# Spreading two loads over attention's steps, reordering the seam with two banks of values on ScalarE, and adding the router's tiles on GpSimd

**Profile.** One profiled execution on the slowest core, in us unless ns is written; L12 is line 12 of the kernel. 1 busy time (PEld: TensorE's weight loads), 2 busy tenths in 40 slices (PEclk: granted clock), 3 DMA queues, 4 the chain that ended last, 5 costly groups with the idle time before them and its releaser, 6 DMA issues.

```text
span 4918.8 us, 167454 instructions
## 1 busy us (share of the span) xinstructions
PE 4399.6 (89%) x69572; PEld 3527.6 (72%) x69572; DVE 3684.5 (75%) x8857; ACT 2131.2 (43%) x3774; POOL 949.7 (19%) x1221
## 2 busy tenths in 40 slices
PE   7999799999988999999889999999898999999687
PEld 5777577777776777777767777777677777777465
DVE  7888677777767777777777777777778777777456
ACT  3333344444444444444444444444444434444333
POOL 4444111111111111111111111111111111111355
PEclk9999799999999999999989999999999999999799
DMA  2222211111111111111211111111122222222253
GB/s 66 69 69 72 60 46 46 46 46 46 46 52 49 42 49 46 46 45 46 52 38 37 43 51 49 47 49 49 26 63 56 58 62 62 54 62 70 58 145 90
DMA packets 401315, 271.04 MB, mean 55 GB/s; under 512 B 20381, under 2 KB 382613, under 8 KB 400629
## 3 DMA queue, kind: packets, MB, share of 16 engines
q1 hardware_dynamic: 380149, 194.00, 14.6%
q10 hardware_dynamic: 20480, 67.13, 5.6%
HBM read 125.01 MB, written 68.94 MB: 39 GB/s over the span
## 4 chain that ended last, share of the span: by engine, by line
PE 56%; DVE 19%; ACT 10%; issue 9%; SPq 2%; DMA 1%; POOL 1%; ACTq 1%; DVEq 0%; POOLq 0%
PE ps L547 11%; PE ps L599 6%; PE ps L624 6%; PE ps L611 5%; PE ps L497 5%; PE ps L583 5%; PE ps L529 4%; DVE Vd L1113 4%; ACT qf L846 3%; PE ps L563 3%; ACT kT L856 2%; PE ps L442 2%; PE ps L752 2%; PE ps L471 2%; DVE QC L1136 1%
## 5 line engine op out<-in xcount | busy, mean ns | idle before, releaser
L1155 DVE TENSOR_REDUCE mx<-ps 128x8 f32<-128x512 f32 x640 | 439.2, 686 | 494.2 <-PE ps L599 446.7
L547 PE MATMUL ps<-QA,RA 128*128 128x32 bf16 x8192 | 676.6, 177 | 73.1 <-ACT relT L883 24.1
L547 PEld LDWEIGHTS ps<-QA,RA 128*128 128x128 bf16 x8192 | 628.7, 96 | 106.9 <-issue 42.4
L547 PE MATMUL ps<-QC,RC 128*128 128x32 bf16 x8192 | 670.7, 177 | 8.1 <-issue 8.1
L547 PE MATMUL ps<-QA,RB 128*128 128x32 bf16 x8192 | 670.9, 177 | 3.8 <-issue 3.7
L547 PEld LDWEIGHTS ps<-QA,RB 128*128 128x128 bf16 x8192 | 630.1, 96 | 12.4 <-issue 11.0
L547 PEld LDWEIGHTS ps<-QC,RC 128*128 128x128 bf16 x8192 | 627.8, 96 | 5.1 <-issue 5.1
L1411 POOL TENSOR_SCALAR rstd<-mv 128x4 f32<-128x4 f32 x320 | 84.4, 264 | 2782.1 <-DVE mv L1041 2536.9
L923 ACT ACTIVATE PT<-ps 128x512 f32<-128x512 f32 x640 | 381.4, 596 | 518.8 <-PE ps L611 518.6
L624 PE MATMUL ps<-Vd,PT 128*64 128x66 f32 (+1 forms) x10240 | 448.2, 232 | 25.6 <-DVE osb L1172 23.2
L1159 DVE TENSOR_TENSOR S<-ps,mx 128x512 f32<-128x512 f32 x640 | 442.5, 691 | 21.9
(11 more groups left out here) (176 smaller groups left out, 9268.7 us busy)
## 6 DMA issues: line engine op xcount, KB each, us to landing
xs<-a_scr SPq DMA_DIRECT2D x64, 512.0 KB, 6.3
xr<-a_scr SPq DMA_DIRECT2D x64, 512.0 KB, 6.5
a_scr<-xr SPq DMA_DIRECT2D x48, 512.0 KB
t_scr<-xr SPq DMA_DIRECT2D x32, 512.0 KB, 4.0
QC<-QA ACTq DMA_DIRECT2D x64, 256.0 KB, 3.7
QA<-QA ACTq DMA_DIRECT2D x64, 256.0 KB, 3.4
QC<-kE ACTq DMA_DIRECT2D x64, 256.0 KB, 3.6
QA<-kE ACTq DMA_DIRECT2D x64, 256.0 KB, 5.2
```

Of the source, the lines that this page charges most:

```text
L547: last = nc.tensor.matmul(dst, r[:, hp, 2 * (WIN - 1 - t):2 * (2 * WIN - 1 - t)], q[:, hp // 2, hp % 2, t, :], start=i == 0, stop=i == 2, ...
L1155: own.made(nc.vector.tensor_reduce(mx[:, n % 2, :], bank, AX_X, ALU.max))
```

**Starting point.**

| what | value |
|---|---|
| median of 3 runs | 4918.0 us |
| the profiled execution's own time | 4920.59 us |
| its span | 4918.8 us |
| TensorE busy | 4399.6 us (89%) |
| VectorE busy | 3684.5 us (75%) |
| ScalarE busy | 2131.2 us (43%) |
| GpSimd busy | 949.7 us (19%) |
| share of the chain that ended last | PE 56%, DVE 19%, ACT 10%, issue 9% |

**Reference program.**

```python
def reference(x, ...):
    x = x + _L0_conv_ref(_gn(x), ...)          # 8 heads of 16, windows of 64
    t = _to_tokens(x)
    t = t + _L1_attn_ref(_ln_t(t), ...)        # 4 layers of helper()
    t = t + _L1_ffn_ref(_ln_t(t), ...)         # top 2 of 8 experts, chosen per image
    return _from_tokens(t, x)

def _swin(x, ...):                             # 8 heads of 32, windows of 64
    q, k, v = split(x @ Wqkv.T)
    content = einsum('bhwtd,bhwsd->bhwts', q + rcb, k) * DKEY ** (-0.5)
    rel_logits = einsum('bhwtd,hpd->bhwtp', q + rpb, pos @ Wrel.T)
    attn = softmax(content + _rel_shift(rel_logits))
    return einsum('bhwts,bhwsd->bhwtd', attn, v) @ Wout.T + bout

def helper(x, i):
    x = x + _swin(_ln(x), ...)
    h = relu(_dwconv(_ln(x) @ W1[i].T + b1[i], Wdw[i], bdw[i]))
    return x + h @ W2[i].T + b2[i]

def _L1_ffn_ref(x, ...):
    logits = mean(x, axis=1) @ Wr + br
    ...
```

**Modification.** It moves three kinds of work. The loads of `xs` are issued by halves when the scores of attention's steps 2 and 4 are ready, and in the first three layers those of `xr` at 9 and 11, where they were issued as soon as their buffers were free. At a layer's end the next layer's start weights are loaded ahead of them. In the seam, jobs Q4, Q5 and R0 stand earlier, the last bank-1 part (p3 with its two DMAs) moves from attention's step 0 into the seam, and ScalarE alone evicts the values' banks 6 and 7 that it shared with VectorE. The router's 8 tiles of an image are added on GpSimd, and TensorE multiplies one sum by ones.

```diff
-               "P3 H2 V2 V3 H3 P4 V4 V5 H4 V6 V7 H5 M0 M1 H6 H7 Y0 Q4 Q5 Y1 Q6 M2 Q7 M3 Y2 B0 B1 B2 B3 F0 R0 p0 F1 R1 "
-               "p1 Y3 R2 p2 F2 R3 F3 R4")
+               "P3 H2 V2 V3 H3 P4 V4 V5 H4 V6 V7 H5 M0 M1 H6 H7 Q4 Q5 Y0 Y1 Q6 M2 Q7 R0 M3 Y2 B0 B1 B2 B3 "
+               "p0 F0 R1 p1 Y3 F1 R2 p2 F2 R3 p3 F3 R4")
...
+V_DVE = 6
 PARTS_AT = 0
-PARTS_DONE = 3
+PARTS_DONE = 4
...
+        usums = work[:, 1, 0:2 * BLK].rearrange("p (i x) -> p i x", i=2)
...
                 if k == NB:
                     pe.wait_ge(v_act.sem, v_act.at(it, NW // 4))
-                    pe.wait_ge(v_dve.sem, v_dve.at(it, NW // 4))
+                    pe.wait_ge(v_dve.sem, v_dve.of(it, lt, V_DVE))
...
             if job == "R":
                 if k == 0:
+                    pe.wait_ge(q_taken.sem, q_taken.of(it, lt, CH * NB - 1))
+                if k == 1:
                     pe.wait_ge(q_taken.sem, q_taken.of(it, lt, CH * NB))
                     pe.wait_ge(k_taken.sem, k_taken.of(it, lt, CH * NB))
...
         def pe_usum(pe, p):
-            pe.wait_ge(u_ready.sem, u_ready.at(p, NB))
             for i in range(2):
-                for n in range(8):
-                    last = nc.tensor.matmul(ps[0][:, 2 * i:2 * i + 2], xr[:, 8 * i + n, :], ones[:, 0:2],
-                                            start=n == 0, stop=n == 7, skip_group_check=True)
-                last.then_inc(usum_ready.sem, 1)
+                pe.wait_ge(u_added.sem, u_added.at(p, i + 1))
+                nc.tensor.matmul(ps[0][:, 2 * i:2 * i + 2], usums[:, i, 0:C], ones[:, 0:2],
+                                 start=True, stop=True, skip_group_check=True).then_inc(usum_ready.sem, 1)
...
             if job == "V":
                 act.wait_ge(v_ready.sem, v_ready.at(it, k + 1))
-                for h2 in range(2):
-                    dst, src = v_views(lt, k, 0, h2)
-                    last = nc.scalar.activation(dst, src, ACT.Copy)
+                for w2 in range(1 if lt is None or k < V_DVE else 2):
+                    for h2 in range(2):
+                        dst, src = v_views(lt, k, w2, h2)
+                        last = nc.scalar.activation(dst, src, ACT.Copy)
                 last.then_inc(v_act.sem, 1)
...
-            if job == "p" and k == 1:
-                act_parts(act, lt, 1, 0)
+            if job == "p" and k in (1, 3):
+                act_parts(act, lt, 1, k // 2)
...
-                if lt is not None and n == PARTS_AT:
-                    act_parts(act, lt, 1, 1)
...
-            if job == "V":
+            if job == "V" and (lt is None or k < V_DVE):
                 dve.wait_ge(v_ready.sem, v_ready.at(it, k + 1))
...
+        def pool_usum(pool, own, p):
+            for i in range(2):
+                pool.wait_ge(u_ready.sem, u_ready.at(p, 2 * i + 2))
+                a, b = [xr[:, 8 * i + 4 * h:8 * i + 4 * h + 4, :].rearrange("p n c -> p (n c)") for h in range(2)]
+                own.made(nc.gpsimd.tensor_tensor(usums[:, i, :], a, b, ALU.add))
+                own.wait()
+                own.made(nc.gpsimd.tensor_tensor(usums[:, i, 0:2 * C], usums[:, i, 0:2 * C], usums[:, i, 2 * C:], ALU.add))
+                own.wait()
+                nc.gpsimd.tensor_tensor(usums[:, i, 0:C], usums[:, i, 0:C], usums[:, i, C:2 * C], ALU.add).then_inc(u_added.sem, 1)
...
+        XS_AT = (2, 4)
+        XR_AT = (9, 11)
+
+        def sp_load_at(sp, dst, done, at, it, src, row0, step):
+            for i in range(2):
+                sp.wait_ge(s_ready.sem, s_ready.at(it, at[i]))
+                apart(sp)
+                sp.dma_start(dst[:, i * 8:(i + 1) * 8, :], tile_rows(src, row0 + i * step)).then_inc(done.sem, 16)
...
                         lt = l * pairs + b
                         sp.wait_ge(xn_ready.sem, xn_ready.at(lt, NB))
                         apart(sp)
-                        sp_load(sp, a_scr, (b + 1) * (2 * ROWS) + par * SHIFT, ROWS)
+                        sp_load_at(sp, xs, x_in, XS_AT, lt + pairs, a_scr, (b + 1) * (2 * ROWS) + par * SHIFT, ROWS)
                         sp.wait_ge(stored_a, pairs * 32 + lt * 96)
                         apart(sp)
-                        sp_load_xr(sp, a_scr, b * (2 * ROWS) + par * SHIFT, ROWS)
+                        sp_load_at(sp, xr, xr_in, XR_AT, lt + pairs, a_scr, b * (2 * ROWS) + par * SHIFT, ROWS)
...
                     sp.wait_ge(stored_a, pairs * 32 + lt * 96)
-                    sp_load_xr(sp, a_scr, (pairs - 1) * (2 * ROWS) + par * SHIFT, ROWS)
...
-                    sp_load(sp, a_scr, (1 - par) * SHIFT, ROWS)
                     load_start(l + 1)
+                    sp_load_at(sp, xs, x_in, XS_AT, it, a_scr, (1 - par) * SHIFT, ROWS)
+                    sp_load_at(sp, xr, xr_in, XR_AT, it, a_scr, (pairs - 1) * (2 * ROWS) + par * SHIFT, ROWS)
```

More of the change, by code:

```diff
@@ L270, in build @@
         v_act = signal("v_act", NW // 4)
-        v_dve = signal("v_dve", NW // 4)
+        v_dve = signal("v_dve", V_DVE, NW // 4)
         parts_ready = signal("parts_ready", 2 * CH)
@@ L311, in build @@
         u_ready = signal("u_ready", NB)
+        u_added = signal("u_added", 2)
         usum_ready = signal("usum_ready", 2)
@@ L387, in build @@
         block = ctx.enter_context(nc.Block())
-        OWN0, OWN_GN, OWN_START, OWN1, OWN3 = 43, 7, 7, 48, 12
+        OWN0, OWN_GN, OWN_START, OWN1, OWN3 = 43, 7, 8, 48, 12
         OWN_ROW = 8
@@ L454, in pe_start @@
                     pe.wait_ge(v_act.sem, v_act.at(it, k - 3))
-                    pe.wait_ge(v_dve.sem, v_dve.at(it, k - 3))
+                    pe.wait_ge(v_dve.sem, v_dve.of(it, lt, k - 3))
                 w, cols = (wvc, 2 * HP * DC) if lt is None else (wv, 2 * HP * DH)
@@ L632, in pe_attention @@
                 pe.wait_ge(v_act.sem, v_act.at(it, NW // 4))
-                pe.wait_ge(v_dve.sem, v_dve.at(it, NW // 4))
+                pe.wait_ge(v_dve.sem, v_dve.of(it, lt, NW // 4))
             else:
@@ L1448, in pool_attention @@
                     pool_rstd(pool, own, lt + 1, k, stats_ready, rstd_ready)
+            if p:
+                pool_usum(pool, own, p - 1)
         def pool_end(pool, own, it, lt, job, k):
@@ L1500, in pair @@
                 def pair(l, lt, between, next_layer=None, p=None):
-                    own = Own(pool, pool_own, base + 4 + lt * 8 + ((p - 1) * NB if p else 0))
+                    own = Own(pool, pool_own, base + 4 + lt * 8 + ((p - 1) * (NB + 4) if p else 0))
                     pool_attention(pool, own, lt + pairs, lt, between is BETWEEN, p)
@@ L1513, in _ @@
                 base = pairs * 5 + layers * pairs * 8
-                base = base + (pairs - 1) * NB
-                pool_urstd(pool, Own(pool, pool_own, base), pairs - 1)
-                base = base + NB
+                base = base + (pairs - 1) * (NB + 4)
+                own = Own(pool, pool_own, base)
+                pool_urstd(pool, own, pairs - 1)
+                pool_usum(pool, own, pairs - 1)
+                base = base + NB + 4
                 pool.wait_ge(r_in, 32)
@@ L1650, in last_pass @@
                         sp.wait_ge(xn_ready.sem, xn_ready.at(lt, NB))
-                        sp_load(sp, a_scr, (p + 1) * (2 * ROWS) + par * SHIFT, ROWS)
+                        sp_load_at(sp, xs, x_in, XS_AT, lt + pairs, a_scr, (p + 1) * (2 * ROWS) + par * SHIFT, ROWS)
                     if p:
```

**Outcome.** The kernel now needs 3.9% less time.

The changed kernel takes 4732.7 us (median of four runs, 4728.62 to 4734.15), 0.9609 of the kernel before (95% interval 0.958 to 0.9639), whose median beside it was 4920.9 us. The forecast was 4748 us in 4680 to 4840.

What follows compares the result with a forecast made beforehand. TensorE was taken to bound attention's later steps, stopping for other engines in the seam and attention's start. Gains of 140, 30 and 12 us made 182 off 4918; 170 was taken, giving 4748 us, range 4680 to 4840.

Steps and rivals of the forecast that it cites:

- A pass gains 4.5 us: Seam and attention's start together: 2.5 us and 2 us credited in each of 31 passes, 140 us in all.
- Attention's start gains 2 us: Attention's first steps: spreading loads and moving ScalarE's 3.01 us issue of two DMAs into the seam frees relative-key evictions, 2 us.
- Q4 can't start a full 1.95 us sooner: Seam: ScalarE takes four of VectorE's last eight value copies, but H5 to H7 then queue behind its longer V6 and V7.
- Q4 and Q5 evicted ahead of the relu: Seam: early eviction of Q4 and Q5 lets R0 and F0 follow closely; 2.5 us a pass credited.
- the seam's 3.5: TensorE's waits in the seam, at Q4, R0 and the feed-forward product: 3.5 us a pass, of which 2.5 were credited.
- The router's sums leave TensorE: Router: one matmul in eight stays of 36.8 us, GpSimd adds in idle time; about 30 us go.
- Layer ends give back 12 us: Three layer ends wait 20.5 us for weights queued behind loads; issuing the weights first gives back about 12 us.
- The 12 us taken off the sum of 182: Whole kernel: waits partly return elsewhere, ScalarE being nearly full in mid-seam, so 170 us was taken instead of 182.

**Why the prediction was right, and where it wasn't.**

The time was forecast as 4748 us and came out as 4732.7, from gains in the two places that were named, by mechanisms named only in part; a third gain that was named brought nothing. A pass is the work of one pair of images in one layer, 16 steps of attention and the seam to the next pass; the four layers have 32.

**Main cause.** The gain of 188 us is two gains that add up, both mostly of time in which TensorE stood still or ran at 1.2 GHz behind a stop. With early loads and the last bfloat16 part of the queries (p3, with its two DMAs) in attention's step 0 put back together, the kernel took 4835.9 us, 103 over the change. With the seam's order, the shared banks and the longer wait of R0 (the first product with the relative keys) put back together it took 4818.6, 86 over. The two sum to 189 us. By ratios to the kernel before, which differ a little from run set to run set, they are 2.2 and 2.0 points of 3.9.

**A pass gains 4.5 us, 140 us in 31 passes.** Right in kind, low in size. A pass inside a layer went from 121.6 to 116.1 us, 5.5 us, and all 31 passes together gained 176 us, the layer ends' part among them.

**Attention's start gains 2 us, since ScalarE's 3.01 us of issuing two DMAs among the loads holds up the relative keys.** The place was right and the loads were, but not the mechanism. The gain was 2.7 us in steps 3 to 7, behind step 0. The two issues took 1.99 us on average before, not the 3.01 of the one pass quoted, and 1.16 after. With p3 and its issues put back but the loads spread, the kernel took 4740.4 us, 8 more; with early loads put back but p3 in the seam, 4785.2, 52 more. With both put back it took 4835.9, so beside early loads p3's place is worth another 51 us. But no wait for relative keys grew with it: these steps had 27 stops of TensorE over 0.5 us in 21 passes instead of 18, and 3.90 us a pass at 1.2 GHz instead of 2.18. What stood in the way was TensorE's own stream: 1.80 us of stops a pass before, 1.72 of them in places where nothing is waited for, and 2.11 us at 1.2 GHz. After the change, 0.02 and none. Each of the 67 stops over 0.5 us in the three kernels with early loads (the kernel before, and the changed one with early loads and with early loads and p3 put back) ended 1.2 to 1.7 us after a 16 KB instruction packet had landed. They stand at fixed places of TensorE's program, 125 products apart, and at the commonest of them the packet started 3.04 us after the product 125 places earlier before the change and 0.94 us after it. So the fetch of TensorE's instructions came late while loads, store and copies ran together. No run delayed the fetch by itself, and what held the packets' start is not shown.

**Q4 can't start a full 1.95 us sooner, since H5 to H7 queue behind ScalarE's longer copies.** Q4 is the fifth job of queries and keys, H7 the last of the feed-forward's first layer. Right. Q4 started 0.2 us sooner after the first product of values: VectorE's wait of 1.95 us became a wait of 2.3 us at H7. With all eight banks of values shared again the kernel took 4740.3 us, 7.6 more, within what the runs resolve.

**Q4 and Q5 evicted ahead of the relu let R0 and F0 follow closely: 2.5 us of the seam's 3.5.** The size was right (2.7 us from the output projection's first product to the next pass), and the cause was more than the order. The old order alone took 4746.0 us, 13 more than the change; order and shared banks 4778.1, 45 more; order, banks and R0's wait 4818.6, 86 more. The step that the forecast passed over is the last: R0 now waits for seven of the eight query evictions and for no key eviction, where it waited for all eight of both. Where ScalarE's last key eviction no longer gated R0, 1.0 us a pass of waiting and 1.1 us a pass at 1.2 GHz went, 40 us in all; this was measured in the old order only, not alone in the new one.

**The router's sums leave TensorE: 30 us.** This step failed. The 36.8 us of products went, but a wait as long took their place. The products stood behind VectorE's last normalised tile, and GpSimd's additions stand there too. Its second image takes three dependent additions of 1.26, 0.73 and 0.46 us, and begins only when VectorE is done, whose four instructions took 2.67 us beside GpSimd's first additions against 1.11 a step earlier. TensorE waited 30.3 us for these sums in six passes. With TensorE's own sums put back the kernel took 4728.7 us, no different, and steps 12 and 13 of attention in the last layer took 11.25 us against 11.14. Only behind the last pair was the sum done sooner: 115.4 us after that pass's start, against 119.5 with TensorE's own sums, and of that 1.9 us were left at the kernel's end. What was missed is that an engine freed of work at a point of the chain gains only if the substitute is shorter from the same releaser.

**Layer ends give back 12 us.** High: the three passes that end a layer gained 8.1 us each against 5.5 in the others, 8 us more in all. The stop of 6.8 us each at the weights fell to 1.6. But the other passes lost stops in these steps as well, which the layer ends didn't have, so attention's steps 3 to 7 gained 5.7 us there against 2.7 elsewhere.

So the sum was right to 15 us by some luck, because errors met. Passes and layer ends were credited with 152 us and gave 176; the router was credited with 30 and gave nothing that the runs resolve; the other 12 us of the 188 lie ahead of these passes (3.5) and behind them (8.1). The 12 us taken off the sum of 182 for waits that return elsewhere were tied to no place.

**What to carry to other kernels.**

When TensorE's stream stops "for nothing" inside long rows of small products, look at what the DMA engines do then: here, issuing large loads at a few spaced steps, just ahead of their use, removed these stops though no load was ever late. Edits that ease the same stretch can hide each other's worth, so undo them together as well as singly: here 13 and 7 us alone were 45 together, and 86 with the wait beside them (by ratios 22, 15, 67 and 99). Before moving work to an idle engine, time the chain from what releases it to what needs it, not the work that it takes away.

**What was not expected of the hardware.**

- TensorE's instruction packets and its stops, as above: up to 3.5 us in one stop. Before the packets at the 18 places above started, the DMA engines had moved 228 to 315 GB/s over 2 us; in the kernel after, 2 to 237.
- A stop costs more than itself. In attention's steps 3 to 7 with early loads and p3 back in step 0, 1.91 us of stops a pass came with 3.90 us at 1.2 GHz, and the stretch was 3.26 us longer than the change's 16.16. The 2.32 us stop at H7 after the change is followed by the lower clock too (H7, Q4 and its key product, of two instructions each, take 1.60, 1.91 and 1.44 us where the next such products take 1.02).
- VectorE's four normalising instructions on `xr` took 2.67 us while GpSimd added, against 1.11 us a step earlier; the longest single one in these steps is 1080 ns against a median of 341 (1359 ns behind the last pair), and before the change none exceeded 346. The Trainium skill ("SBUF — State Buffer", section on who interferes with whom) says that `tensor_scalar` can enter a mode with two ports, one of which it then shares with GpSimd, and that one engine then blocks the other. The trace agrees in that the slow instructions are those beside GpSimd's addition; it doesn't show the mode.
